# Graph attention layer: last loop turn peeled without its look-ahead, and edge-list copies issued from GpSimd

### What does this kernel compute?

```python
k = (h @ Wk.T + bk).reshape(n, H, DK); q = (h @ Wq.T + bq)...; v = (h @ Wv.T + bv)...
k = jnp.einsum('nhd,hde->nhe', k, rel_att)
v = jnp.einsum('nhd,hde->nhe', v, rel_msg)
score = jnp.einsum('ehd,ehd->eh', q[dst], k[src]) * rel_pri / sqrt_dk
m = jax.ops.segment_max(score, dst, num_segments=n)
ex = jnp.exp(score - m[dst])
z = jax.ops.segment_sum(ex, dst, num_segments=n)
attn = ex / z[dst]
agg = jax.ops.segment_sum(v[src] * attn[:, :, None], dst, num_segments=n)
trans = agg.reshape(n, D_OUT) @ Wa.T + ba
alpha = jax.nn.sigmoid(skip)
out = layernorm(x + trans * alpha + h * (1.0 - alpha))
```

### Which lines change?

The loop makes 34 turns instead of 35 (`cnt_i` is one less), and a last turn of three chunks stands after it in straight code, with `visit(c, ahead)`, where `ahead` is 2, 1 and 0. With `ahead` 1 the work for the chunk two on is left out, with 0 also that for the next. SyncE's last turn loads no further chunk, and GpSimd gathers one more chunk after its loop, 105 gathered chunks instead of 107. The 16 copies of the edge lists and the three of zeros are issued by GpSimd, after its `padi` tile is set, instead of by SyncE. At the very end, the steps that finish the last two chunks stand in another order. The diff:

```diff
@@ -345,9 +345,10 @@
             return bass.AP(t, first, [[width, rows or t.shape[0]], [-1, n]])
 
         def turns(eng):
+
             eng.wait_ge(tables, 1)
             eng.wait_ge(cnt_rdy, 1)
-            return eng.value_load(cnt_i[0:1, 0:1], min_val=1, max_val=SM // R3 - 1)
+            return eng.value_load(cnt_i[0:1, 0:1], min_val=-(-J // R3) - 1, max_val=SM // R3 - 2)
 
         N_CONST = 5
 
@@ -386,36 +387,11 @@
 
             load_tile(Tile2(0, 0), 0)
             load_tile(Tile2(0, 1), STEP)
-            for pad, arr in ((dst_pad, dst), (src_pad, src)):
-                sp.dma_start(bass.AP(pad.tensor, RW + F + 1, [[RW, J - 2], [1, EC + 2]]),
-                             bass.AP(arr.tensor, EC - 1, [[EC, J - 2], [1, EC + 2]])).then_inc(pads_in, 16)
-                sp.dma_start(bass.AP(pad.tensor, F + 2, [[EC // A0, A0], [1, EC // A0]]),
-                             bass.AP(arr.tensor, 0, [[EC // A0, A0], [1, EC // A0]])).then_inc(pads_in, 16)
...
             with sp.Fori(0, PL - 1) as i:
                 for b in range(2):
                     x_next = sp.snap(i * (2 * STEP) + (b + 2) * STEP)
                     load_tile(Tile2(i, b + 2), x_next)
             load_tile(Tile2(PL, 0), (N - 2 * P) * D)
-            sp.wait_ge(zero_rdy, 1)
-            sp.dma_start(rows1(res_dram, N * D), zero_rows).then_inc(zeros_in, 16)
-            for k in range(2):
-                sp.dma_start(bass.AP(q_dram.tensor, N * QW + k * (QW // 2), [[QW, P], [1, QW // 2]]),
-                             zero_rows[:, 0:QW // 4].bitcast(BF16)).then_inc(zeros_in, 16)
             n = turns(sp)
             sp.wait_ge(pads_in, 256)
             sp.wait_ge(zeros_in, 48)
@@ -480,15 +456,16 @@
                     carry_sums(c, R3 * i + b)
                     load_residual(c, R3 * i + b)
                     store_rows(c.plus(-2), R3 * i + b)
-            store_rows(Chunk(n, -2), R3 * n)
-            store_rows(Chunk(n, -1), R3 * n + 1)
-            sp.wait_ge(out_done, Chunk(n, -1).at(32))
+            for b in range(R3):
+                c = Chunk(n, b)
+                carry_sums(c, R3 * n + b)
+                load_residual(c, R3 * n + b)
+                store_rows(c.plus(-2), R3 * n + b)
+            store_rows(Chunk(n, 1), R3 * n + R3)
+            store_rows(Chunk(n, 2), R3 * n + R3 + 1)
+            sp.wait_ge(out_done, Chunk(n, 2).at(32))
             sp.nop(nofuse=True)
             sp.dma_start(out[N - P:N], last_dram[P:2 * P]).then_inc(last_out, 16)
-            sp.wait_ge(idx_in[2], Chunk(n, 2).landed(32))
-            sp.nop(nofuse=True)
-            sp.wait_ge(q_in[2], Chunk(n, 2).landed())
-            sp.nop(nofuse=True)
             sp.wait_ge(last_out, 16)
 
         @block.gpsimd
@@ -519,6 +496,32 @@
             pool.memset(zero_rows, 0.0).then_inc(zero_rdy, 1)
             pool.memset(padi[:, 0:T], 1 << 20).then_inc(pad_tile, 1)
             pool.memset(padi[:, T:2 * T], 0).then_inc(pad_tile, 1)
+
+            for pad, arr in ((dst_pad, dst), (src_pad, src)):
+                pool.dma_start(bass.AP(pad.tensor, RW + F + 1, [[RW, J - 2], [1, EC + 2]]),
+                             bass.AP(arr.tensor, EC - 1, [[EC, J - 2], [1, EC + 2]])).then_inc(pads_in, 16)
+                pool.dma_start(bass.AP(pad.tensor, F + 2, [[EC // A0, A0], [1, EC // A0]]),
+                             bass.AP(arr.tensor, 0, [[EC // A0, A0], [1, EC // A0]])).then_inc(pads_in, 16)
+                pool.dma_start(bass.AP(pad.tensor, F + 2 + EC, [[1, 1], [1, 1]]),
+                             bass.AP(arr.tensor, EC, [[1, 1], [1, 1]])).then_inc(pads_in, 16)
+                pool.dma_start(bass.AP(pad.tensor, (J - 1) * RW + F + 1, [[1, 1], [1, 1]]),
+                             bass.AP(arr.tensor, (J - 1) * EC - 1, [[1, 1], [1, 1]])).then_inc(pads_in, 16)
+                pool.dma_start(bass.AP(pad.tensor, (J - 1) * RW + F + 2, [[(L - 1) // A1, A1], [1, (L - 1) // A1]]),
+                             bass.AP(arr.tensor, (J - 1) * EC, [[(L - 1) // A1, A1], [1, (L - 1) // A1]]))\
+                    .then_inc(pads_in, 16)
+            pool.wait_ge(pad_tile, 2)
+            for k, pad in enumerate((dst_pad, src_pad)):
+                pool.dma_start(bass.AP(pad.tensor, 0, [[RW, 1], [1, F + 2]]), padi[0:1, k * T:k * T + F + 2])\
+                    .then_inc(pads_in, 16)
+                pool.dma_start(bass.AP(pad.tensor, RW, [[RW, J - 1], [1, F + 1]]), padi[0:J - 1, k * T:k * T + F + 1])\
+                    .then_inc(pads_in, 16)
+                pool.dma_start(bass.AP(pad.tensor, EP - TAIL, [[T, 16], [1, T]]), padi[0:16, k * T:(k + 1) * T])\
+                    .then_inc(pads_in, 16)
+            pool.wait_ge(zero_rdy, 1)
+            pool.dma_start(rows1(res_dram, N * D), zero_rows).then_inc(zeros_in, 16)
+            for k in range(2):
+                pool.dma_start(bass.AP(q_dram.tensor, N * QW + k * (QW // 2), [[QW, P], [1, QW // 2]]),
+                             zero_rows[:, 0:QW // 4].bitcast(BF16)).then_inc(zeros_in, 16)
             after(pool.iota(grid[:, :], pattern=[[-1, G]], base=0, channel_multiplier=1,
                             allow_small_or_imprecise_dtypes=True))
             after(pool.iota(nu[:, :], pattern=[[-1, P]], base=P, channel_multiplier=0,
@@ -604,9 +607,7 @@
             with pool.Fori(0, n) as i:
                 for b in range(R3):
                     gather(Chunk(i, b + 2))
-            for q, (g0, gn) in enumerate(PAIRS):
-                pool.wait_ge(gat[1][q], Chunk(n, 1).landed(16 * gn))
-                pool.nop(nofuse=True)
+            gather(Chunk(n, 2))
 
         @block.tensor
         def _(pe):
@@ -688,11 +689,13 @@
                     last = nc.tensor.transpose(MASKT[:, m * P:(m + 1) * P], mlc[:, m], ident[:, :])
                 last.then_inc(mask_T, 1)
 
-            def onehot_unit(c, t):
+            def onehot_unit(c, t, ahead):
 
                 g0, gn = FOURS[t]
-                if t < 2:
+                if t < 2 and ahead:
                     pe.wait_ge(ohT_cp, c.plus(1).at(NT, NT - 1 + t))
+                elif t < 2:
+                    pe.wait_ge(oh_cp, c.plus(-1).at(NT, NT - 1 + t))
                 else:
                     pe.wait_ge(oh_cp, c.at(NT, t - 1))
                 nc.tensor.matmul(ps_oh[t % 2][:, 0:gn * P], codesT[:, c.slot],
@@ -785,39 +788,54 @@
                 spread_q(Chunk(0, 0), q)
             for q in range(3):
                 spread_q(Chunk(0, 1), q)
+            def visit(c, ahead=2):
+
+                p, n1, n2 = c.plus(-1), c.plus(1), c.plus(2)
+                tails_T(c)
+                onehot_unit(c, 0, ahead)
+                onehot_unit(c, 1, ahead)
+                if ahead >= 1:
+                    spread_q(n1, 3)
+                carries_T(c)
+                if ahead >= 1:
+                    spread_q(n1, 4)
+                onehot_unit(c, 2, ahead)
+                onehot_unit(c, 3, ahead)
+                if ahead >= 2:
+                    codes_T(n2)
+                if ahead >= 1:
+                    spread_q(n1, 5)
+                    spread_q(n1, 6)
+                if ahead >= 2:
+                    onehotT_unit(n2, 0)
+                    masks_T(n2)
+                if ahead >= 1:
+                    spread_q(n1, 7)
+                if ahead >= 2:
+                    onehotT_unit(n2, 1)
+                finish_T(p, 1 + ahead)
+                if ahead >= 2:
+                    onehotT_unit(n2, 2)
+                    spread_q(n2, 0)
+                finish_mm(p)
+                aggregate(c, 0)
+                if ahead >= 2:
+                    onehotT_unit(n2, 3)
+                aggregate(c, 1)
+                aggregate(c, 2)
+                if ahead >= 2:
+                    spread_q(n2, 1)
+                    spread_q(n2, 2)
+                aggregate(c, 3)
+
             n = turns(pe)
             with pe.Fori(0, n) as i:
                 for b in range(R3):
-                    c = Chunk(i, b)
-                    p, n1, n2 = c.plus(-1), c.plus(1), c.plus(2)
-                    tails_T(c)
...
-            finish_T(Chunk(n, -1), 2)
-            finish_mm(Chunk(n, -1))
+                    visit(Chunk(i, b))
+            for b in range(R3):
+                visit(Chunk(n, b), R3 - 1 - b)
+            finish_T(Chunk(n, 2), 0)
+            finish_mm(Chunk(n, 2))
 
         @block.scalar
         def _(act):
@@ -1021,41 +1039,54 @@
                     copy_onehotT(k, t)
             STEPS0 = count[0]
             K_ACT = 4 * R3
+            def visit(c, ahead=2):
+
+                p, n1, n2, old = c.plus(-1), c.plus(1), c.plus(2), c.plus(-2)
+                if ahead >= 2:
+                    edge_codes(n2, c)
+                statistics(old, c)
+                copy_onehot(c, 0)
+                if ahead >= 2:
+                    masks(n2, c)
+                copy_onehot(c, 1)
+                if ahead >= 2:
+                    square_high(n2)
+                copy_sums(p)
```

(167 more changed lines are left out.)

### What did one profiled run look like?

The page is one execution under the profiler, slowest core; times in us unless marked ns, Lnnn a source line. Parts: engine busy times, 40 slices in busy tenths (PEclk is TensorE's granted clock), DMA queues, the critical chain, the costliest instruction groups (busy, mean ns, idle before and its releaser), DMA issues.

```text
span 2406.1 us, 54299 instructions
## 1 busy us (share of the span) xinstructions
PE 2169.9 (90%) x12483; PEld 1489.6 (62%) x12483; DVE 2063.3 (86%) x4740; ACT 1062.8 (44%) x3241; POOL 1565.7 (65%) x1674
## 2 busy tenths in 40 slices
PE   3799977999999999999999999999999999999995
PEld 2466644666666666666666666666666666666663
DVE  3467756999999999999999999999999999999994
ACT  0223324444444545544444444444454444444442
POOL 5000007777777777777777777777777777777774
PEclk7899998999999999999999999999999999999996
DMA  1577767888888888888888888888888888888888
GB/s 55 185 257 256 255 223 234 247 249 250 249 245 248 246 248 251 247 247 246 248 251 247 247 247 247 251 249 244 248 247 250 252 247 247 246 250 251 246 245 149
DMA packets 294460, 574.17 MB, mean 239 GB/s; under 512 B 71664, under 2 KB 178925, under 8 KB 294427
## 3 DMA queue, kind: packets, MB, share of 16 engines
q0 software_dynamic: 128400, 420.84, 59.6%
q1 hardware_dynamic: 124507, 95.33, 12.4%
q10 hardware_dynamic: 41536, 57.82, 7.0%
HBM read 473.32 MB, written 102.24 MB: 239 GB/s over the span
## 4 chain that ended last, share of the span: by engine, by line
POOL 38%; PE 32%; issue 16%; DMA 9%; SPq 2%; DVE 2%; POOLq 1%; DVEq 0%; ACT 0%; ACTq 0%
POOL kv L597 38%; PE bank L758 10%; DMA kv<-kv_rows,src_l 7%; PE bank L656 7%; PE bank L728 4%; PE bank L660 3%; PE bank L775 2%; SPq L392 1%; PE bank L776 1%; PE bank L714 1%; PE bank L768 1%; PE bank L646 1%; DMA kv<-x 1%; DVE tn L1301 1%; DMA sum_rows<-acc 1%
## 5 line engine op out<-in xcount | busy, mean ns | idle before, releaser
L597 POOL DMA_INDIRECT kv<-kv_rows,src_l x1605 | 1529.9, 953 | 807.6 <-issue 472.9
L758 PE MATMUL bank<-kv,onehot 128*128 128x264 f32 x3150 | 790.2, 399 | 4.4 <-DVE kv L1318 1.8
L758 PEld LDWEIGHTS bank<-kv,onehot 128*128 128x128 f32 x3150 | 594.4, 196 | 136.1 <-issue 30.7
L1226 DVE TENSOR_TENSOR prod<-kv,bank 128x512 f32<-128x512 f32 x848 | 534.0, 638 | 159.0 <-DMA kv<-kv_rows,src_l 117.8
L728 PE MATMUL bank<-qs,onehotT 128*128 128x256 bf16 x4788 | 642.7, 277 | 7.4 <-DVE prod L1226 7.2
L728 PEld LDWEIGHTS bank<-qs,onehotT 128*128 128x128 bf16 x4788 | 437.3, 99 | 140.0 <-issue 47.0
L1311 DVE TENSOR_TENSOR kv<-kv,bank 128x1024 f32<-128x1024 f32 (+1 forms) x420 | 471.7, 1142 | 7.7 <-DMA z_first<-sum_rows 7.7
L1233 DVE TENSOR_REDUCE score<-prod 128x32 f32<-128x1024 f32 (+1 forms) x424 | 476.2, 1143 | 0.1
L954 ACT ACTIVATE onehot<-bank 128x512 f32<-128x512 f32 (+1 forms) x420 | 235.7, 561 | 234.8 <-PE bank L698 232.5
L1006 ACT ACTIVATE yy<-yy,ln 128x256 f32<-128x256 f32 x107 | 64.2, 600 | 513.0 <-DVE ln L1343 513.0
L963 ACT ACTIVATE onehotT<-bank 128x512 bf16<-128x512 f32 (+1 forms) x428 | 235.8, 552 | 0.9 <-PE bank L714 0.9
(11 more groups left out here) (193 smaller groups left out, 2173.4 us busy)
## 6 DMA issues: line engine op xcount, KB each, us to landing
kv<-kv_rows,src_l POOLq DMA_INDIRECT x1605, 3.8
kv_rows<-kv ACTq DMA_DIRECT2D x49, 512.0 KB, 2.8
qs<-q_rows SPq DMA_DIRECT2D x108, 192.0 KB
q_rows<-kv ACTq DMA_DIRECT2D x49, 384.0 KB, 3.3
sum_rows<-acc SPq DMA_DIRECT2D x105, 132.0 KB
result<-yy SPq DMA_DIRECT2D x107, 128.0 KB
last_rows<-yy SPq DMA_DIRECT2D x107, 128.0 KB
xr<-res_rows SPq DMA_DIRECT2D x105, 128.0 KB, 3.4
```

What stands on the lines that cost most here:

```text
L597: pool.indirect_dma_start(out=kv[:, c.slot, g, 0:2 * D], out_offset=None, in_=kv_dram, in_offset=bass.IndirectOffsetOnAxis(ap=src_l[:, c.s ...
L758: last = nc.tensor.matmul(ps_agg[:, 0:WC], onehot[:, g], kv[:, c.slot, g, D:D + WC], start=(g == 0), stop=(g == G - 1))
L1226: v.tensor_tensor(prod[:, q // 2 % 2, g0 % 4:g0 % 4 + gn], kv[:, k.slot, g0:g0 + gn, 0:D], ps_q[(k.slot * NQ + q) % 3][:, 0:gn * D].rearra ...
```

### How fast was the old version?

| what | value |
|---|---|
| median of 3 runs | 2406.15 us (2405.55 to 2406.3) |
| the profiled execution's own time | 2407.89 us |
| its span in the trace | 2406.1 us |
| TensorE matmul busy | 2169.9 us (90%) |
| VectorE busy | 2063.3 us (86%) |
| GpSimd busy | 1565.7 us (65%) |
| ScalarE busy | 1062.8 us (44%) |
| indirect gathers | 1605, 1529.9 us busy on GpSimd |
| mean granted TensorE clock | 0.955 of full speed |

### What was predicted before the run?

It took SyncE's queue to limit the start, and carries waiting under unused gathers to hold up the end. 2406 us less 31 (start) less 14 (end) gave about 2360 us, range 2345 to 2377.

### Faster or slower?

Change in run time: -3.2%.

The changed kernel takes 2328.62 us, median of 4 runs (2328.1 to 2328.91), against 2406.23 us for the kernel before beside it: a ratio of 0.9677, 95% interval 0.9664 to 0.9689. It is 77.6 us faster, and outside the range that was given (2345 to 2377).

A forecast was written before the change was run, and what follows sets the result against it.

The forecast's parts named there:

- The start: Kernel start: with the copies on GpSimd's queue, tile 2 lands at 40 to 48 us instead of 75; gain 27 to 35 us.
- 9.08 and 26.38 us: SyncE's queue at the start: the times for which two of its 19 pad and zero copies hold it.
- The end: Kernel end: without 30 unused gathers and work for a next chunk, the chain leaves GpSimd; gain 10 to 16 us.
- The carries: Last step: waits of 12.22 us for the store of the sums and 10.65 for the carried row fall to about 3 each.
- The last step: Kernel end: falls from about 26 to about 14 us, as multiplications for a next chunk also leave VectorE's order.
- The finish: Very end of the kernel: its reordered steps give 2 us.
- The 2 to 4 us taken off: Deduction from the end's gain: 2 to 4 us for code run once outside the loop and TensorE at lower clock.
- The step before the last store: Kernel end, the step before the last one: gives 2 to 3 us.
- that nobody uses: Last step: unused gathers, 30 of about 1.25 us pace, make the DMA share of 0.91 under which the carries wait.
- the multiplications in VectorE's order: Last step: multiplications for a next chunk leave VectorE's order, part of its fall from about 26 to about 14 us.
- The strongest way to slower: Start: copies on GpSimd's queue crawl, pads land over 50 us after the projection, loop starts late; about 2425 us; slower 0.03.

### Why was the prediction right on the mechanisms and wrong on both sizes?

The measured gain of 77.6 us comes mainly from two DMA faults that the change removes. First, 52.2 us (the 19 copies moved alone: 2353.91 us against 2406.15). On SyncE's queue the two copies of 103 rows, 767.3 KB each, ran on about one of 16 DMA engines (share 0.07, 27 GB/s), and the load of the third double tile of x (tile 2) stood behind them. Splitting each into 96 and 7 rows, on the same queue, gave back 43.4 us by itself (2362.76 us). Second, 24.1 us (the peeled turn alone: 2382.1 us), most of it from the gathers for chunks that do not exist, all of one row: naming different rows in the padding, with nothing left out, gave 15.5 us (2390.67 us).

- **Direction, and that the two gains add: right.** It forecast faster, 2360 us in 2345 to 2377; the kernel took 2328.62. Measured apart the two parts give 52.2 and 24.1, and together 77.6.
- **The start, forecast 27 to 35 us (31 in the sum), measured 52.2: the term that failed most.** The forecast let tile 2 be loaded once tile 0 is transposed, at about 35 us, from a count of 25 matmuls in the stretch from 20 to 40 us. In the timeline of the kernel before, the first transposes of x stand at 24.45 us. The load also waits for VectorE's residual of tile 0, which the forecast left out; both were done by 26.7 us in the changed kernel, and the load was issued at 26.94. The forecast allowed it 5 to 13 us to land; it took 2.98. TensorE began on tile 2 at 29.96 us, not at 40 to 48, which is 45.5 us before the old 75.44. About 3 us more came from the clock: after its idle time TensorE began at half clock (0.50 from 60 to 80 us), and from the first transposes of tile 2 to the end of its projection it took 8.7 us (75.44 to 84.15), against 5.8 at full clock (29.96 to 35.78). That makes 48.4 of the 49.1 us by which the first store of the sums came earlier with the copies alone moved. Some 3 us more came later in the kernel, and their cause is open.
- **Why the queue stood still: seen as a stall, not understood.** The forecast named by their time, "9.08 and 26.38 us", two entries of SyncE's queue: copies of 15 rows, issued right behind the large ones. They were bystanders: with the 103-row copies split they held it 0.85 and 0.83 us. The forecast got by without this, since everything moved; what moving only those two would have brought was not tried.
- **The end, forecast 10 to 16 us (14 in the sum), measured 24.1.** The carries fell as foreseen (the last store of the sums from 12.22 to 2.00 us). Three sizes were off.
  - The last step was taken to last 26 us, to 2381 or 2382, but the sums of the last chunk are copied out only at 2386.92: from the store of the sums to that copy it went from 30.8 to 13.2 us, 17.6 less, where 12 was forecast. With different rows in the padding and nothing left out it was 16.5, so most of this is the gathers of one row.
  - The finish, from that copy to the end of the span, went from 19.2 to 13.2 us, 6.0 less, where 2 was forecast. Of these, 4.1 lie before VectorE's last residual, which began 7.74 us after the copy before and 3.65 after. The new order of the finish is most of it: before, VectorE came to the last sums 3.10 us after the copy, behind the steps of the older chunk, and after the change 0.49 us. The gathers of one row have little part in it: with different rows it was still 3.10 and 7.49 us, and the finish 17.9. The new order was not run by itself.
  - The 2 to 4 us taken off for code that runs once and for a lower clock did not show: what the clock took (30 matmuls in 8.75 us at a granted clock of 0.74, instead of the 7.05 that 16 in 3.76 us at full clock give) is already in the 13.2 us. The step before the last store, forecast to give 2 to 3 us, gave 1.9 with the peeled turn alone (20.4 to 18.5 us) and 4.5 in the changed kernel (to 15.9), one trace each.
- **Which part of the look-ahead cost: right in kind, more one-sided than said.** The forecast named both the gathers "that nobody uses" and the multiplications in VectorE's order. With the engines' work left out but the gathers kept, of row 0, the last stretch was 46.9 us, against 50.0 with both. With different rows it was 31.4, and with no gathers 26.4. So of 23.6 us, taken away in this order, the one row is 15.5, the gathers as such 5.0, and the engines' work with the reordered finish 3.1. What the engines' work would bring with no gathers beside it was not measured. The forecast did not see that these gathers read one row 128 times, though it could be read from `memset(padi[:, T:2 * T], 0)` beside the 160 GB/s at a DMA share of 0.91.
- **The strongest way to slower, pads that crawl on GpSimd's queue: did not happen.** The two big copies landed 6.5 us after their issue, at 5.4 and 8.4 us, and GpSimd, its tables done at 52.4 us, then idled 258 us before its first gather.
- **A side effect that the forecast did not have.** GpSimd's 19 issues push its large table work back, from 12.5 to 22.8 us, so that it no longer runs beside VectorE's copies that the weight folding needs. This goes with 5.8 of the 8.9 us by which moving the copies beat splitting them: VectorE's copy of 128x256 took 0.29 us instead of 3.38, and the first transposes of x came at 23.28 us instead of 29.05. Instead, in the changed kernel, the table work stands beside VectorE's first residual, 3.98 us instead of 0.76, which holds back the load of tile 2 by about 3 us. The link to GpSimd rests on operations that begin and end together in the trace; it was not taken away by itself.
- **Open:** why 128 reads of one row are slower than of 128 different rows, 0.31 us a packet against 0.18, and how few different rows are enough; and why the loop was some 5 us shorter in the traces where GpSimd copies the edge lists.

### What carries over to other kernels?

When a queue stalls at one line, look at the DMA share meanwhile. One sixteenth, as here, points to an earlier copy that runs on one engine. On SyncE's queue the cure was its row count (96 rows and the rest apart, 43.4 us); on GpSimd's the copy of 103 rows was fast as it stood. Padding indices of a gather should not all name one row (15.5 us here), and look-ahead past the end is not free even when nobody waits for it: its transfers run beside the last carries and stores, where nothing else hides them (5.0 us with different rows). Count a step's gain to the instruction that ends it, and price what stands behind it in the same queues.

### What did the runs show of the hardware that was not expected?

- A copy of 103 rows from HBM to HBM ran at 27 GB/s and a share of 0.07 on SyncE's queue, and landed in 6.5 us (about 121 GB/s) on GpSimd's; in 96 and 7 rows the stall on SyncE's was gone too, at 198 GB/s and a share of 0.68.
- Gathers of 128 times the same row of 2 KB took 0.31 us a packet and 13.9 us to landing, against 0.18 and 3.7 to 3.8 us for different rows; a store of 132 KB beside them took 12.22 us, against 3.96 beside gathers of different rows and 2.00 at a DMA share of 0.12.
- VectorE's copy of 128x256 from SBUF to SBUF took 3.38 us beside a GpSimd operation on two tensors that took 3.42, and 0.29 us otherwise; its residual, which reads two SBUF tensors (128x512), took 3.98 us beside such work and 0.76 without. The Trainium skill, GPSIMD Engine Reference, says in its specifications that GpSimd shares its SBUF interfaces with VectorE, with contention for VectorE's operations in a 2-port mode or with two inputs from SBUF. The trace agrees for the residual, which has two such inputs; whether the copy ran in a 2-port mode no run here shows.
